# Scattering the routed experts' outputs to a node-ordered table, so that the final pass reads plain contiguous rows

## The chip, the cores and the metric

The kernel runs on one core of one Trainium2 chip. The metric is device time in microseconds (us) for one execution of the whole program; lower is better.

## What is computed

One layer of a graph network with 8192 nodes of 512 features: a normalisation, a message-passing sum over 139264 edges, a linear attention over all nodes, and then, on the normalised result, a mixture of experts. Only that last part is touched here:

```python
hs = gelu(einsum('td,nfd->ntf', t, sw1) + sb1)            # 2 shared experts
shared = einsum('ntf,ndf->td', hs, sw2) + sb2.sum(axis=0)
probs = softmax(t @ gate_w.T + gate_b)
top_v, top_i = top_k(probs, 2)                            # 2 of 8 routed experts per node
hr = gelu(einsum('td,efd->etf', t, rw1) + rb1)
oe = einsum('etf,efd->etd', hr, rw2) + rb2
routed = einsum('etd,te->td', oe, cw)                     # cw holds top_v at top_i
x = x + (shared + routed)
```

All values are float32. Each node has two choices, so there are 16384 pairs of node and choice. A routed expert works only on the pairs that chose it.

## The kernel before

The program is a chain of stages, each a block of its own in which every engine has a hand-written instruction stream; engines wait for one another by semaphores, and a stage starts when all engines have left the one before. The order of the work is the order of the streams; no planner sets it. The stages that matter here are the last three.

**Places** (`places_stage`, from line 1155). The pairs are sorted by expert into *slots*: each expert gets whole tiles of 128 slots, 136 tiles in all (`SLOT_TILES`), so some slots at the end of an expert's last tile stay empty. VectorE counts the pairs of each expert and writes to `T.spot` the slot of every pair (line 1264). Then, by 128 small matmuls of one-hot tables (line 1306), it inverts that list: `T.ids` holds for every slot the node that it serves, 0 for an empty one (line 1292). Beside it, the expert weights are loaded (lines 1216 to 1219), ScalarE rounds them to a high part, and GpSimd subtracts to get the low part (line 1210).

**Routed** (`routed_stage`, from line 1311). A loop over the 136 slot tiles, four to a turn of the hardware loop. GpSimd copies the tile's 128 node numbers to `idx_r` (line 1358), waits for its own copy, and starts an indirect DMA that gathers the 128 rows of 512 floats from `yn_dram` (line 1360; the trace calls the four landing buffers `w`, since they lie in the room of an older tile of that name). TensorE transposes the rows (line 1445), multiplies by the expert's first weights (line 1463), transposes the hidden layer (line 1452) and multiplies by the second (line 1473); ScalarE and VectorE move the results between. VectorE adds the second bias into one of four output buffers (line 1392; `ob` in the code, `dst_w` in the trace), and SyncE (SP) stores that buffer to `slots_dram`, whose rows stand in slot order, by a plain DMA of 256 KB (line 1349).

**Combine** (`combine_stage`, from line 1498). A loop over the 64 tiles of 128 nodes, with rings of four buffers. SP loads the tile's rows of `y_dram` (what the layer has so far) to `acc_c` (line 1522). GpSimd copies the tile's 2 x 128 slot numbers to `idx_c` (line 1530) and starts two indirect DMAs that gather the two chosen slots' rows to `rows_c` (line 1533). VectorE adds the summed bias (line 1546), then each choice times its probability (lines 1550 and 1554), and ScalarE's queue stores the result to `out` (line 1563). TensorE and ScalarE compute nothing here.

On GpSimd, `wait_apart` (line 64) is a wait that is followed by a semaphore increment, ahead of the indirect DMA that needs the index.

## Time and profile before

| what | value |
|---|---|
| median of three runs | 4978.0 us (4971.0 to 4986.0) |
| span of the profiled execution | 4973.2 us |
| its TensorE busy time | 3909.8 us (79%) |
| its VectorE, ScalarE, GpSimd busy time | 2389.1, 554.3, 2646.4 us |
| its DMA traffic | 602.8 MB, 121 GB/s over the span |
| routed stage, first slot tile's node numbers to last output | 4199.4 to 4730.5 us |
| combine stage, first load to the end | 4733.0 to 4973.2 us |

The profiled execution has no time beside its span; the median of the runs is 4.8 us above that span. Busy time counts compute and, on GpSimd, the making of indirect DMAs. The trace names the engines PE (TensorE), DVE (VectorE), ACT (ScalarE), POOL (GpSimd) and SP (SyncE); a name with a q is that engine's DMA queue.

### The profile page before, as it was taken

Reading aid. Unit: us, or ns where it says so; the run is one execution under the profiler, and the core shown is the slowest. Engines: PE = TensorE matmul, PEld = TensorE weight load, DVE = VectorE, ACT = ScalarE, POOL = GpSimd, SP = SyncE. Lnnn points to the kernel's source line nnn. Section 1 sums busy time; section 2 is a strip of 40 time slices with the busy share of each in tenths; the row PEclk is TensorE's granted clock in tenths of the full one; section 3 lists DMA queues with packets and bytes.
Section 4 is the critical chain, followed back from the end, with each engine's and each line's share of the span. In section 5 each row is a group of like instructions: output and inputs, shape, how many; then the busy total and the mean of one; then the engine's idle time right before and its main releaser. Section 6 shows DMA issues by size and latency. Waiting matters only on the chain. (4 is left out here: it accounts for less than half of the span.)

```text
span 4973.2 us, 53042 instructions
## 1 busy us (share of the span) xinstructions
PE 3909.8 (79%) x12281; PEld 1919.4 (39%) x12282; DVE 2389.1 (48%) x5007; ACT 554.3 (11%) x970; POOL 2646.4 (53%) x2956
## 2 busy tenths in 40 slices
PE   4878678687686765999989898999899986999900
PEld 1124344343343432333333333333455534888800
DVE  7864334334343313555555555555333338555555
ACT  5001111111111100000000000000111111333300
POOL 0047777777777714777777777777000003323266
PEclk7579889899898877999999999999899988999955
DMA  0021011111110108777777777777111121444388
GB/s 18 2 69 36 27 44 35 32 38 35 43 35 27 35 31 269 215 215 214 216 214 218 212 217 213 217 214 210 66 61 57 60 95 70 136 136 137 129 276 275
DMA packets 282210, 602.81 MB, mean 121 GB/s; under 512 B 70790, under 2 KB 108422, under 8 KB 279788
## 3 DMA queue, kind: packets, MB, share of 16 engines
q0 software_dynamic: 157568, 406.59, 28.1%
q1 hardware_dynamic: 115308, 178.29, 10.3%
q10 hardware_dynamic: 9216, 16.78, 0.9%
q14 instruction: 96, 0.79, 0.1%
q8 instruction: 22, 0.36, 0.0%
HBM read 479.84 MB, written 121.63 MB: 121 GB/s over the span
## 5 line engine op out<-in xcount | busy, mean ns | idle before, releaser
L858 POOL DMA_INDIRECT rows<-h_dram,idx x1216 | 1164.2, 957 | 437.3 <-issue 289.2
L942 PE MATMUL sums<-rows,onehot 128*128 128x512 f32 x2432 | 1212.3, 619 | 192.4 <-DMA rows<-h_dram,idx 136.3
L535 POOL DMA_INDIRECT recs_dram<-ring_r,ring_i x1088 | 1055.2, 970 | 349.0 <-issue 323.1
L942 PEld LDWEIGHTS sums<-rows,onehot 128*128 128x128 f32 x2432 | 405.6, 189 | 988.6 <-DMA rows<-h_dram,idx 450.7
L893 DVE TENSOR_TENSOR y<-y,sums 128x512 f32 x608 | 417.1, 686 | 683.3 <-PE sums L942 672.9
L875 DVE TENSOR_SCALAR onehot<-iota_f,dw 128x128 f32<-128x128 f32 x1226 | 370.6, 358 | 0.0
L725 PE MATMUL tr<-ident,qn 128*128 128x128 f32 x256 | 47.3, 345 | 326.8 <-DVE qT L642 326.8
L1014 POOL TENSOR_TENSOR rstd<-mv,half 128x4 f32<-128x4 f32 x16 | 16.1, 1009 | 522.3 <-DVE mv L1035 522.3
L1136 PE MATMUL up<-tT,w 128*128 128x512 f32 x512 | 255.3, 662 | 0.0
L1148 PE MATMUL down<-mix,hT 128*128 128x512 f32 x512 | 231.4, 596 | 5.9 <-ACT hT L1026 5.9
L1021 ACT ACTIVATE pr<-logit 128x32 f32<-128x32 f32 x16 | 3.7, 229 | 2064.0 <-DVE logit L1065 2064.0
L928 PE MATMUL o_ps<-mix,qT_sb 128*128 128x512 f32 x512 | 230.2, 592 | 0.0
L584 DVE TENSOR_SCALAR xn<-xin,mv,rstd 128x512 f32<-128x512 f32 x68 | 34.0, 558 | 404.7 <-POOL rstd L518 404.7
L706 PE MATMUL mm<-w_q,xnT 128*128 128x512 f32 x512 | 224.4, 597 | 0.8 <-DMA w_g<-in_w_gnn 0.8
L731 PE MATMUL mm<-w_g,xnT 128*128 128x512 f32 x512 | 224.5, 596 | 0.0
L718 PE MATMUL mm<-w_v,xnT 128*128 128x512 f32 x512 | 222.3, 592 | 0.0
L712 PE MATMUL mm<-xnT,w_k 128*128 128x512 f32 x512 | 222.3, 592 | 0.0
L1360 POOL DMA_INDIRECT w<-yn_dram,idx_r x136 | 132.2, 972 | 113.0 <-POOL idx_r L1358 108.4
L1358 POOL COPY idx_r<-ids 128x1 int32 (+1 forms) x136 | 24.8, 182 | 300.1 <-PE tr_r L1445 238.5
L1533 POOL DMA_INDIRECT rows_c<-slots_dram,idx_c x128 | 145.2, 1135 | 72.6 <-POOL idx_c L1530 51.8
L725 PEld LDWEIGHTS tr<-ident,qn 128*128 128x128 f32 x256 | 39.3, 180 | 339.2 <-DVE qT L642 309.6
L1136 PEld LDWEIGHTS up<-tT,w 128*128 128x128 f32 x512 | 108.5, 215 | 134.4 <-issue 134.4
(250 smaller groups left out, 5028.3 us busy)
## 6 DMA issues: line engine op xcount, KB each, us to landing
slots_dram<-dst_w SPq DMA_DIRECT2D x136, 256.0 KB, 2.0
rows<-h_dram,idx POOLq DMA_INDIRECT x1216, 3.7
xin<-in_x SPq DMA_DIRECT2D x17, 1024.0 KB, 7.0
recs_dram<-ring_r,ring_i POOLq DMA_INDIRECT x1088
qT_sb<-qT_dram SPq DMA_DIRECT2D x65, 256.0 KB, 4.2
qT_dram<-qT SPq DMA_DIRECT2D x16, 1024.0 KB, 5.1
h_dram<-h_sb POOLq DMA_DIRECT2D x16, 1024.0 KB, 4.8
y<-in_x SPq DMA_DIRECT2D x8, 2048.0 KB, 22.3
```

The costliest lines, as they stand in the source:

```text
L535: pool.indirect_dma_start(out=A["recs"][:, :], out_offset=bass.IndirectOffsetOnAxis(ap=ring_i[:, h, c:c + 1], axis=0), in_=ring_r[:, h, c, ...
L706: ins = nc.tensor.matmul(mm[:, a, :], xnT[:, u, k, a * P:(a + 1) * P], w_q[:, k, :], start=(k == 0), stop=(k == K - 1))
L712: ins = nc.tensor.matmul(mm[:, j, :], w_k[:, k, j * P:(j + 1) * P], xnT[:, u, k, :], start=(k == 0), stop=(k == K - 1))
L718: ins = nc.tensor.matmul(mm[:, a, :], xnT[:, u, k, a * P:(a + 1) * P], w_v[:, k, :], start=(k == 0), stop=(k == K - 1))
L731: ins = nc.tensor.matmul(mm[:, a, :], xnT[:, u, k, a * P:(a + 1) * P], w_g[:, k, :], start=(k == 0), stop=(k == K - 1))
L858: pool.indirect_dma_start(out=rows[:, slot, :], out_offset=None, in_=A["h"][:, :], in_offset=bass.IndirectOffsetOnAxis(ap=idx[:, u, c:c + ...
L875: ins = nc.vector.tensor_scalar(onehot[:, bank(s), h, :], T.iota_f[:, :], dw[:, slot, c:c + 1], dw[:, slot, CHUNKS + c:CHUNKS + c + 1], AL ...
L893: nc.vector.tensor_tensor(y[:, t, :], y[:, t, :], sums[:, bank(s), :], ALU.add).then_inc(S["n_y"], 1)
L928: ins = nc.tensor.matmul(o_ps[:, :], qT[:, i, k, :], T.mix[:, k, :], start=(k == 0), stop=(k == K - 1))
L942: ins = nc.tensor.matmul(sums[:, bank(s), :], onehot[:, bank(s), h, :], rows[:, slot, :], start=(h == 0), stop=(h == 1))
L1136: ins = nc.tensor.matmul(up[:, c, :], w1[:, e, k, c * P:(c + 1) * P], tT[:, u, k, :], start=(k == 0), stop=(k == K - 1))
L1148: ins = nc.tensor.matmul(down[:, a % 2, :], hT[:, e, c, a * P:(a + 1) * P], w2[:, e, c, :], start=(e == 0 and c == 0), stop=(e == SHARED - ...
```

## The change

Every routed row is written to the place where the final pass will want it. `slots_dram` becomes a table of 2 x 8192 rows ordered by node and choice, followed by 136 x 128 rows that nobody reads, one for each slot, where empty slots put their rows.

- Places: the inverted table now carries 2 x node + choice + 1 instead of the node, so that 0 marks an empty slot. From it VectorE makes two lists per slot: the node (for the gather) and the destination row (for the scatter).
- Routed: SP's plain store is gone. GpSimd copies both lists' columns, gathers tile j, then waits for the output of tile j - 5 and scatters it by an indirect DMA. A ring of eight index columns keeps them until then.
- Combine: GpSimd's stream is gone. SP loads, after each tile of `y_dram`, the tile's 128 x 2 rows as one plain DMA of 512 KB (4 KB a partition). VectorE's arithmetic is the same.
- To have enough semaphores, those of the first stage are cleared and freed after it, with a barrier of all engines.

```diff
@@ places_stage
-                nc.gpsimd.iota(node_i[:, :], pattern=[[P, TILES], [0, 2]], base=0, channel_multiplier=1).then_inc(S["consts"], 1)
+                nc.gpsimd.iota(node_i[:, :], pattern=[[2 * P, TILES], [1, 2]], base=1, channel_multiplier=2).then_inc(S["consts"], 1)
+                nc.gpsimd.iota(away_i[:, :], pattern=[[P, SLOT_TILES]], base=2 * N, channel_multiplier=1).then_inc(S["consts"], 1)
...
+                nc.vector.tensor_copy(away[:, :], away_i[:, :])
...
-                nc.vector.tensor_copy(T.ids[:, :], inv[:, 0:SLOT_TILES])
+                link(nc.vector.tensor_scalar(code[:, :], inv[:, 0:SLOT_TILES], -1.0, 0.0, ALU.add, ALU.max))
+                nc.vector.tensor_copy(code_i[:, :], code[:, :])
+                link(nc.vector.scalar_tensor_tensor(out=away[:, :], in0=inv[:, 0:SLOT_TILES], scalar=0.0, in1=away[:, :],
+                                                    op0=ALU.is_equal, op1=ALU.mult))
+                nc.vector.tensor_scalar(T.ids[:, :, 0], code_i[:, :], 1, None, ALU.arith_shift_right)
+                link(nc.vector.tensor_tensor(away[:, :], away[:, :], code[:, :], ALU.add))
+                nc.vector.tensor_copy(T.ids[:, :, 1], away[:, :])
@@ routed_stage
-            @block.sync
-            def _(sp):
-                for j, it, u in four(sp):
-                    sp.wait_ge(S["s_ob"], j + 1)
-                    sp.dma_start(o3[:, bass.ds(j, 1), :], ob[:, u:u + 1, :]).then_inc(S["s_st"][u], 16)
...
+                def fetch(j, slot, u, first, reused):
+                    if not first:
+                        pool.wait_ge(S["s_tr"], j - 3)
+                    if reused is not None:
+                        pool.wait_ge(S["s_st"][u], reused)
+                    nc.gpsimd.tensor_copy(idx[:, slot, :], T.ids[:, bass.ds(j, 1), :].rearrange("p o i -> p (o i)")).then_inc(S["s_idx"], 1)
+                    wait_apart(pool, S["pool_passed"], S["s_idx"], j + 1)
                     pool.indirect_dma_start(out=rows[:, u, :], out_offset=None, in_=A["yn"][:, :],
+                                            in_offset=bass.IndirectOffsetOnAxis(ap=idx[:, slot, 0:1], axis=0)).then_inc(S["s_rows"][u], 16)
+                def spread(k, slot):
+                    wait_apart(pool, S["pool_passed"], S["s_ob"], k + 1)
+                    pool.indirect_dma_start(out=A["slots"][:, :], out_offset=bass.IndirectOffsetOnAxis(ap=idx[:, slot, 1:2], axis=0),
+                                            in_=ob[:, slot % 4, :], in_offset=None).then_inc(S["s_st"][slot % 4], 16)
...
+                with pool.Fori(1, SLOT_TILES // RING) as it:
+                    for v in range(RING):
+                        fetch(it * RING + v, v, v % 4, False, it * 32 + 16 * (v // 4 - 1))
+                        spread(it * RING + v - LAG, (v - LAG) % RING)
@@ combine_stage
+        rows4 = A["slots"][0:2 * N, :].rearrange("(t p i) d -> p t i d", p=P, i=2)
...
                         sp.dma_start(acc[:, u:u + 1, :], y3[:, bass.ds(it * RING + u, 1), :]).then_inc(S["f_ld"][u], 16)
-            @block.gpsimd
-            def _(pool):
...
-                        for i in range(2):
-                            pool.indirect_dma_start(out=rows[:, u, i, :], out_offset=None, in_=A["slots"][:, :],
-                                                    in_offset=bass.IndirectOffsetOnAxis(ap=idx[:, u, i:i + 1], axis=0)).then_inc(S["gath"][u], 16)
+                        sp.dma_start(rows[:, u, :, :], rows4[:, bass.ds(it * RING + u, 1), :, :].rearrange("p o i d -> p (o i) d")).then_inc(S["f_rows"][u], 16)
@@ gps_layer
             ranks_stage(nc, A, T, S)
+            nc.clear_and_free_semaphores(ranking)
+            nc.all_engine_barrier()
             keys_stage(nc, A, T, S)
```

How this moves instructions is seen in three places. First GpSimd in the routed stage, two slot tiles inside its loop, before (`idx_r` is the index column, `w` the landing buffers):

```order
L1358 ISA
L1358 COPY idx_r<-ids 128x1
L67 REGISTER_ALU
L1360 DMA w<-yn_dram,idx_r 128x512
L1357 REGISTER_ALU
L1358 ISA
L1358 COPY idx_r<-ids 128x1
L67 REGISTER_ALU
L1360 DMA w<-yn_dram,idx_r 128x512
```

and with the change:

```order
L1366 ISA
L1366 COPY idx_r<-ids 128x2
L67 REGISTER_ALU
L1368 DMA w<-yn_dram,idx_r 128x512
L1374 DMA slots_dram<-dst_w,idx_r 33792x512
L1366 ISA
L1366 COPY idx_r<-ids 128x2
L67 REGISTER_ALU
L1368 DMA w<-yn_dram,idx_r 128x512
L1374 DMA slots_dram<-dst_w,idx_r 33792x512
```

Behind each gather there now stands a scatter of an earlier tile's output, and the next tile's copy and gather come after it.

Second SP in the combine stage, its loop before:

```order
L1522 ISA
L1522 DMA acc_c<-y_dram 128x512
L1521 REGISTER_ALU
L1522 ISA
L1522 DMA acc_c<-y_dram 128x512
```

and with the change:

```order
L1549 ISA
L1549 DMA acc_c<-y_dram 128x512
L1550 ISA
L1550 DMA rows_c<-slots_dram 128x1024
L1548 REGISTER_ALU
L1549 ISA
L1549 DMA acc_c<-y_dram 128x512
L1550 ISA
L1550 DMA rows_c<-slots_dram 128x1024
```

The tile's two chosen rows come as one load on SP's queue behind the load of `y_dram`, where GpSimd gathered them before.

Third VectorE at the end of the places stage, where one instruction (`L1292 CAST ids<-inv_p 128x136`) made the list of nodes; with the change:

```order
L1299 TENSOR_SCALAR code<-inv_p 128x136
L1300 CAST code_i<-code 128x136
L1301 SCALAR_TENSOR_TENSOR away<-inv_p,away 128x136
L1303 TENSOR_SCALAR ids<-code_i 128x136
L1304 TENSOR_TENSOR away<-away,code 128x136
L1305 CAST ids<-away 128x136
```

Six small instructions stand in place of one, and the routed stage starts behind them.

## Rows read from the trace of the kernel before

**Rows 1.** Busy time, clock, DMA share and GB/s by stretch: routed, then combine.
```profile
4190.00:4700.00 510.00, 470.94 (x3128) 407.78 (x3128) 288.87 (x551) 177.50 (x386) 154.68 (x268) 0.99 0.41 134
4733.00:4973.20 240.20, 0.00 (x0) 0.00 (x0) 135.69 (x193) 0.00 (x0) 159.84 (x192) 0.50 0.88 282
```

**Rows 2.** Groups by line, combine stage: count, busy us, mean ns, idle before, releasers.
```profile
L1533 POOL DMA_INDIRECT rows_c<-slots_dram,idx_c x128 | 145.2, 1135 | 72.6 <-POOL idx_c L1530 51.8 <-DVE res_c L1554 11.6 <-issue 9.3
L1550 DVE SCALAR_TENSOR_TENSOR acc_c<-rows_c,prob,acc_c 128x512 f32<-128x512 f32 x64 | 48.3, 755 | 86.9 <-DMA rows_c<-slots_dram,idx_c 86.9
L1554 DVE SCALAR_TENSOR_TENSOR res_c<-rows_c,prob,acc_c 128x512 f32<-128x512 f32 x64 | 48.1, 751 | 10.2 <-DVE acc_c L1550 3.6
L1546 DVE TENSOR_TENSOR acc_c<-acc_c,bias_c 128x512 f32<-128x512 f32 x64 | 43.9, 685 | 0.1
L1530 POOL COPY idx_c<-spot 128x2 int32 (+1 forms) x64 | 14.6, 229 | 25.4 <-POOLq L1344 25.1
```

**Rows 3.** Timeline of POOL in the combine stage: start us, us, instruction, [idle before].
```profile
4761.55 0.20 POOL L1530 COPY idx_c<-spot 128x2 int32 x1
4762.56 0.97 POOL L1533 DMA_INDIRECT rows_c<-slots_dram,idx_c  x1 [0.81 <-POOL idx_c L1530]
4763.84 0.95 POOL L1533 DMA_INDIRECT rows_c<-slots_dram,idx_c  x1 [0.30 <-issue]
...
4947.16 1.50 POOL L1533 DMA_INDIRECT rows_c<-slots_dram,idx_c  x1 [0.81 <-POOL idx_c L1530]
```

**Rows 4.** Timeline of DVE in the combine stage, a tile that waited for nothing.
```profile
4743.25 0.69 DVE L1546 TENSOR_TENSOR acc_c<-acc_c,bias_c 128x512 f32<-128x512 f32 x1
...
4745.43 0.68 DVE L1546 TENSOR_TENSOR acc_c<-acc_c,bias_c 128x512 f32<-128x512 f32 x1
```

**Rows 5.** DMA queues, 4760 to 4940 us (combine): packets, MB, share of 16 engines.
```profile
q0 software_dynamic: 8002, 26.22, 49.5%
q1 hardware_dynamic: 7208, 13.13, 23.1%
q10 hardware_dynamic: 7200, 13.11, 18.9%
```

**Rows 6.** DMA queues, 1880 to 1920 us: SP's 2 MB loads beside gathers.
```profile
q1 hardware_dynamic: 5817, 11.72, 78.9%
q0 software_dynamic: 1150, 3.74, 25.1%
```

**Rows 7.** DMA queues, 4090 to 4110 us: SP's weight loads, 4 KB and more a partition.
```profile
q1 hardware_dynamic: 2104, 8.24, 102.5%
```

**Rows 8.** Groups by line, routed stage.
```profile
L1360 POOL DMA_INDIRECT w<-yn_dram,idx_r x136 | 132.2, 972 | 113.0 <-POOL idx_r L1358 108.4 <-issue 4.6
L1358 POOL COPY idx_r<-ids 128x1 int32 (+1 forms) x136 | 24.8, 182 | 300.1 <-PE tr_r L1445 238.5 <-POOLq L1195 61.6
```

**Rows 9.** VectorE's outputs of the routed stage: ns, first and last start; below, a wait of PE.
```profile
L1392 DVE TENSOR_TENSOR dst_w<-down_r,b2r x136: 690/692/693, 4214.5 to 4729.8; 128x512 f32<-128x512 f32 x136
...
PE tr_r L1445 <- DMA w<-yn_dram,idx_r: 6.0, 2, 5.1
```

**Rows 10.** DMA issues: count, KB each, median us from issue to landing.
```profile
slots_dram<-dst_w SPq DMA_DIRECT2D x136, 256.0 KB, 2.0
...
w<-yn_dram,idx_r POOLq DMA_INDIRECT x136, 3.3
```

**Rows 11.** Timeline at stage ends: first stage, places (start and end), and the last tile.
```profile
296.46 0.73 DVE L246 CAST place_i<-raw 128x1088 int32<-128x1088 f32 x1
297.46 0.41 SPq L497 DMA_DIRECT2D xin<-in_x  x1
...
4086.09 0.24 POOL L1202 IOTA slot_i<- 128x136 int32 x1
...
4198.85 0.30 DVE L1292 CAST ids<-inv_p 128x136 int32<-128x136 f32 x1 [0.59 <-PE inv_p L1306]
...
4968.93 0.75 DVE L1550 SCALAR_TENSOR_TENSOR acc_c<-rows_c,prob,acc_c 128x512 f32<-128x512 f32 x1 [2.43 <-DMA rows_c<-slots_dram,idx_c]
```

More of the change, by code:

```diff
@@ L1181, in places_stage @@
         place = sb("place_f", [P, C])
+        spot = sb("spot", [P, C], I32)
         node_i = sb("node_i", [P, C], I32)
@@ L1186, in places_stage @@
         eof = sb("eof", [1, SLOT_TILES])
+        away_i = sb("away_i", [P, SLOT_TILES], I32)
+        away = sb("away", [P, SLOT_TILES])
+        code = sb("code", [P, SLOT_TILES])
+        code_i = sb("code_i", [P, SLOT_TILES], I32)
         part_i = sb("part_p", [P, 2, C], I32)
@@ L1263, in _ @@
                 link(nc.vector.reduce_sum(place[:, :], rank[:, :, :], AX.X))
[L1264 to L1266 removed]
+                link(nc.vector.tensor_copy(spot[:, :], place[:, :]))
+                nc.vector.tensor_scalar(part_i[:, 0, :], spot[:, :], P - 1, None, ALU.bitwise_and)
+                link(nc.vector.tensor_scalar(part_i[:, 1, :], spot[:, :], 7, None, ALU.arith_shift_right))
                 link(nc.vector.tensor_copy(part[:, :, :], part_i[:, :, :]))
@@ L1321, in routed_stage @@
         w1, w2, b1, b2 = (T.w1h, T.w1r), (T.w2h, T.w2r), T.b1r, T.b2r
-        idx = sb("idx_r", [P, 4], I32)
+        RING = 8
+        LAG = 5
+        idx = sb("idx_r", [P, RING, 2], I32)
         pre = sb("pre", [P, 2, FF])
@@ L1344, in routed_stage @@
         with nc.Block() as block:
-            @block.sync
-            def _(sp):
-                for j, it, u in four(sp):
-                    sp.wait_ge(S["s_ob"], j + 1)
-                    sp.dma_start(o3[:, bass.ds(j, 1), :], ob[:, u:u + 1, :]).then_inc(S["s_st"][u], 16)
-                for u in range(4):
-                    sp.wait_ge(S["s_st"][u], 16 * (SLOT_TILES // 4))
             @block.gpsimd
             def _(pool):
-                for j, it, u in four(pool):
-                    pool.wait_ge(S["s_tr"], it * 4 + u - 3 if not isinstance(it, int) or it else 0)
-                    nc.gpsimd.tensor_copy(idx[:, u:u + 1], T.ids[:, bass.ds(j, 1)]).then_inc(S["s_idx"], 1)
+                def fetch(j, slot, u, first, reused):
[4 more added lines that the diff above has]
+                    nc.gpsimd.tensor_copy(idx[:, slot, :], T.ids[:, bass.ds(j, 1), :].rearrange("p o i -> p (o i)")).then_inc(S["s_idx"], 1)
@@ new lines, in _ @@
+                for j in range(RING):
+                    fetch(j, j, j % 4, j < 4, None)
+                    if j >= LAG:
+                        spread(j - LAG, j - LAG)
+                with pool.Fori(1, SLOT_TILES // RING) as it:
+                    for v in range(RING):
+                        fetch(it * RING + v, v, v % 4, False, it * 32 + 16 * (v // 4 - 1))
+                        spread(it * RING + v - LAG, (v - LAG) % RING)
+                for k in range(SLOT_TILES - LAG, SLOT_TILES):
+                    spread(k, k % RING)
@@ L1363, in _ @@
+                for u in range(4):
+                    pool.wait_ge(S["s_st"][u], 16 * (SLOT_TILES // 4))
             @block.vector
@@ L1503, in combine_stage @@
         RING = 4
-        GATHERED = 16 * PAIRS * ((CHUNKS - 2) // GRING)
-        STORED = 16 * SLOT_TILES // 4
-        idx = sb("idx_c", [P, RING, 2], I32)
+        for name in ("f_rows", "f_st"):
+            S[name] = [ctx.enter_context(nc.semaphore(f"{name}{i}")) for i in range(RING)]
         rows = sb("rows_c", [P, RING, 2, D])
@@ L1522, in _ @@
                         sp.dma_start(acc[:, u:u + 1, :], y3[:, bass.ds(it * RING + u, 1), :]).then_inc(S["f_ld"][u], 16)
-            @block.gpsimd
-            def _(pool):
-                for it in turns(pool, TILES // RING):
-                    for u in range(RING):
-                        t = it * RING + u
-                        pool.wait_ge(S["f_acc"], t - 3 if not isinstance(it, int) or it else 0)
-                        nc.gpsimd.tensor_copy(idx[:, u, :], T.spot[:, bass.ds(t * 2, 2)]).then_inc(S["f_idx"], 1)
-                        wait_apart(pool, S["pool_passed"], S["f_idx"], t + 1)
-                        for i in range(2):
-                            pool.indirect_dma_start(out=rows[:, u, i, :], out_offset=None, in_=A["slots"][:, :],
-                                                    in_offset=bass.IndirectOffsetOnAxis(ap=idx[:, u, i:i + 1], axis=0)).then_inc(S["gath"][u], 16)
+                        sp.dma_start(rows[:, u, :, :], rows4[:, bass.ds(it * RING + u, 1), :, :].rearrange("p o i d -> p (o i) d")).then_inc(S["f_rows"][u], 16)
             @block.vector
@@ L1576, in gps_layer @@
     with ctx:
+        ranking = []
+        for name in "r_cnt r_cld r_part r_ast r_rank r_cps r_raw r_tr r_trfree r_hot r_tot r_start r_carry r_bound r_bfree r_rps r_place".split():
+            S[name] = nc.alloc_semaphore(name=name)
+            ranking.append(S[name])
         for name in ("dve_passed pool_passed linked e_load consts blank "
```

26 lines of the change are left out of this document (10 added, 16 removed).

## The prediction

> **What bounds the kernel now.** The change touches the last 775 of 4973 us, so I read those by stage first [rows 1]. In the routed stage TensorE is busy 471 of 510 us and the DMA engines 0.41 of the time: TensorE sets the pace. In the combine stage TensorE does nothing; the DMA engines are busy 0.88 of 240.2 us. Next I read that stage by lines [rows 2]. VectorE works 48.3 + 48.1 + 43.9 = 140 us and waits 86.9 us, all of it for the gathered rows. GpSimd has no slack: 145.2 + 72.6 of gathers with their waits and 14.6 of copies make 232.4 us, or 3.63 us for each of 64 tiles. Only 11.6 us of that is a wait for VectorE. The timeline shows the rest of a turn: copy 0.20, wait for the copy 0.81, gather 0.97, gap 0.30, gather 0.95, together 3.23 us when nothing resists; some gathers take 1.50 instead [rows 3]. VectorE alone would need 4745.43 - 4743.25 = 2.18 us for a tile [rows 4]. So two things stand close together in this stage: GpSimd's turn, and the DMA engines at about nine tenths. The change removes the first. What it is worth hangs on the second.
>
> **The combine stage, step by step.** Removed: 64 copies and 128 gathers on GpSimd. Added: 64 loads of 512 KB on SP. GpSimd's 3.63 us a tile is gone, and VectorE would allow 64 x 2.18 = 140 us, so the engines' DMA work is late next, and I price that.
>
> - Bytes: chosen rows 33.55 MB, rows of `y_dram` 16.78, bias 0.52, results 16.78: 67.6 MB, as before.
> - Engine time per MB now, as share x 16 x window / MB [rows 5]: gathers 0.495 x 2880 / 26.22 = 54.4 us, loads of SP 0.231 x 2880 / 13.13 = 50.7, stores 0.189 x 2880 / 13.11 = 41.5.
> - Loads elsewhere: when SP has several 2 MB loads queued and the shares of the queues add up to 104%, its loads cost 0.789 x 640 / 11.72 = 43.1 us per MB, and gathers that run beside them 43.0 [rows 6]. SP's weight loads, with at least 4 KB a partition, cost 1.025 x 320 / 8.24 = 39.8 [rows 7].
>
> So the time charged to a read falls when the queue behind it is deep. The trace does not show deep loads with stores beside them. The price of the new loads therefore lies between 39.8 [rows 7] and the 54.4 and 50.7 of this stage [rows 5]. I take 43.1: after the change SP has the loads of up to four tiles, 3 MB, in flight, and nothing but VectorE's progress holds them back, which is nearest to the queued loads of [rows 6]. Stores stay at 41.5. Sum: 50.85 MB x 43.1 = 2192, plus 16.78 x 41.5 = 696, is 2888 engine-us, over 16 engines 180.5 us. That is 2.8 us a tile, above VectorE's 2.18, so the DMA work sets the pace. A buffer's round trip at that pace may take 4 x 2.8 = 11.3 us; VectorE holds it 2.2 us, SP's two issues some 1 us, so 8 us are left for landing, and the queue stays filled. Ahead of the first bytes I put 2.0 us (the landing time of SP's 256 KB transfers in [rows 10]), and behind the last rows the present tail, 4973.2 - 4968.93 = 4.3 us [rows 11]. New stage: 180.5 + 2.0 + 4.3 = 186.8 us against 240.2: **-53.4 us**.
>
> The row of this stage says 0.88 of the DMA time is used already. The Trainium skill ("DMA: Bandwidth & Descriptors", section "Issuing engines are not separate DMA queues") says that transfers end up on the same 16 engines whichever engine starts them, and that starting them elsewhere saves only the starter's time. By that rule alone, with the packets' present prices, nothing but the idle tenth could be won; that is the first rival below.
>
> **The routed stage.** SP's 136 stores go, 136 scatters come to GpSimd, behind each gather. A slot tile takes TensorE's chain (4729.8 - 4214.5) / 135 = 3.82 us [rows 9]. GpSimd's new turn: copy 0.18 and gather 0.97 [rows 8], the wait for the copy 0.81 and the gap 0.30 ahead of the second DMA [rows 3], a scatter, which the trace does not show with 2 KB rows. I bound the scatter by 0.95 and 1.50, the shortest and the long gather of [rows 3], and take 0.97, since in this stage the DMA engines are at 0.41 and all gathers came out at 972 ns [rows 8]. Together 3.23 us, under 3.82.
>
> What is queued behind the wait for the output: the next tile's copy and gather. Gather j + 1 stands behind the scatter of tile j - 5, whose output VectorE finishes about as TensorE starts on tile j - 3. From there: gap 0.30, scatter 0.97, copy 0.18, wait 0.81, landing 3.3 [rows 10], 5.6 us in all; TensorE wants the rows as it starts on tile j, three tiles or 11.5 us later. It waited for gathered rows only twice before, 6.0 us, at the start [rows 9]. VectorE wants the output buffer back four tiles later, and the scatter has at least two of those, 7.6 us, to land. So I cost the body of the stage at nothing; the cover is TensorE's 3.82 us, and if GpSimd's turn passes that, each 0.1 us costs 13.6 us.
>
> At its end SP's last store started 0.0 us behind the output and landed 2.0 us on; a scatter starts 0.30 us behind and, with a gather's landing, takes 3.3 [rows 10]: **+1.6 us**.
>
> **The small edits.** Places: six instructions of at most 0.30 us (that of the one they replace [rows 11]) for one, all ahead of the first gather: +1.5. One more iota ahead of the wait for the constants: +0.2, as the one of [rows 11]; the copy of its result fits where VectorE waits for TensorE. Clearing semaphores and one barrier after the first stage: a change of stage costs 297.46 - 297.19 = 0.27 us [rows 11]; the clearing is not shown; between 0 and 3 us, and I take 1.0. Together **+2.7 us**.
>
> **Sum.** -53.4 + 1.6 + 2.7 = -49.1 us on the profiled span of 4973.2: 4924.1. The median of the runs stands 4.8 us above that span, so 4929.
>
> **Rivals.**
>
> *The engines keep their present prices.* GpSimd's turn only looked like the bound; reads beside stores cost 54.4 and 50.7 whatever queue they are on. For it: SP's plain loads in this very stage cost 50.7, not 43 [rows 5]. Against: that is at a share of 0.92, where the queue is not deep, and gathers cost 43 beside deep loads [rows 6]. Work: 33.55 x 54.4 + 17.3 x 50.7 + 696 = 3398, over 16 is 212.4 us, 31.9 more than I forecast: 4961. This is also where the skill's rule above would leave it.
>
> *GpSimd's turn passes TensorE's in the routed stage*, the rival on the slow side. If every scatter also pays a full 0.81 us to see the output ready and both DMAs take 1.50 [rows 3], a turn is 0.18 + 0.81 + 1.50 + 0.81 + 1.50 = 4.80 us, 0.98 over TensorE's: +133 us, 5062. The whole gain is gone at a turn of 3.82 + 49/136 = 4.18 us. Against: 1.50 appeared where the DMA engines were at 0.88; here they are at 0.41, and the bytes do not change.
>
> *The loads do not run ahead.* If a buffer's round trip rather than the engines sets the pace, for instance because the loads land later than 8 us without the engines being full, a tile could stay at 3.6 us, and only the added 4.3 us remain: 4982. Against: the present loads land in time for VectorE, which waits only for gathers [rows 2].
>
> **How the numbers follow.** Forecast 0.64, present prices 0.24, GpSimd's turn 0.06, loads not ahead 0.06. Low end: rows at 39.8 and the rest as taken give 173.6 us of work, 4922; the 104% of [rows 6] allows another 4%, 167 us, 4915; without the clearing 4914. High end: the first rival with its own +-5, 4965. Range 4913 to 4965; it leaves out both slow cases and the edges of the others, about 2 in 10. A measurement tells 0.3% from no change, 15 us: faster is under 4963. The forecast, 0.64, and 0.17 of the first rival's 0.24 are faster, 0.81; the other 0.07 of it and the third rival, 0.06, are the same, 0.13; the second, 0.06, is slower.
>
> **What the new profile would show.** Right: a combine stage near 187 us, DMA share 0.95 or more in its middle, SP's loads at about 43 us per MB, VectorE still waiting for rows, but less than 86.9 us; in the routed stage 3.8 us between outputs, GpSimd at about 3.2 us of turn and idle for the output, no new waits of TensorE's transposes for rows. Wrong: SP's loads at 50 or more per MB (first rival), outputs of the routed stage further apart with TensorE waiting for rows (second), or a combine stage whose DMA share falls while VectorE waits (third).

## The result, and the profile after

The changed kernel takes **4906.55 us** (median of four runs, 4902.64 to 4908.82) where the kernel before, beside it, takes 4975.27 (4971.04 to 4985.95): a ratio of 0.9859, with a 95% interval of 0.9843 to 0.9874. The forecast was 4929 with a range of 4913 to 4965, so the direction came as forecast, and the gain is 22 us larger than forecast and beyond the low end of the range. The profiled execution has a span of 4902.7 us against 4973.2, which is 70.5 less. The sections below account for those 70.5 us.

First, busy time by stretch, as in [rows 1]: the routed stage, the whole combine stage, and its steady part.

```profile
core 0: us, PE busy (x) PEld busy (x) DVE busy (x) ACT busy (x) POOL busy (x), PEclk, DMA share, GB/s
4190.00:4700.00 510.00, 473.14 (x3176) 408.36 (x3176) 294.89 (x566) 180.53 (x392) 285.91 (x397) 0.99 0.41 135
4731.57:4902.70 171.13, 0.00 (x0) 0.00 (x0) 135.53 (x193) 0.00 (x0) 0.00 (x0) 0.50 1.00 395
4760.00:4880.00 120.00, 0.00 (x0) 0.00 (x0) 99.03 (x142) 0.00 (x0) 0.00 (x0) 0.50 1.04 412
```

The combine stage is 171.1 us long where it was 240.2 [rows 1]: **-69.1 us**. The DMA share went from 0.88 to 1.00 over the stage, and GpSimd does nothing in it. In the routed stage GpSimd's busy time rose from 154.7 to 285.9 us, TensorE's is about as before.

Next the groups by line of VectorE in the combine stage, as in [rows 2]:

```profile
L1566 DVE SCALAR_TENSOR_TENSOR acc_c<-rows_c,prob,acc_c 128x512 f32<-128x512 f32 x64 | 48.1, 752 | 18.9 <-DMA rows_c<-slots_dram 18.2 <-DVE acc_c L1562 0.6
L1570 DVE SCALAR_TENSOR_TENSOR res_c<-rows_c,prob,acc_c 128x512 f32<-128x512 f32 x64 | 48.1, 751 | 8.8 <-DVE acc_c L1566 0.2
L1562 DVE TENSOR_TENSOR acc_c<-acc_c,bias_c 128x512 f32<-128x512 f32 x64 | 43.9, 685 | 0.1
```

Its work is the same to a tenth of a microsecond; its wait for rows fell from 86.9 to 18.2 us, spread over 58 waits of at most 0.6. Third the DMA queues over 120 us in the middle of the stage (packets, MB, share of 16 engines), as in [rows 5]:

```profile
q1 hardware_dynamic: 13592, 37.14, 77.3%
q10 hardware_dynamic: 6778, 12.34, 26.7%
```

The engine time per MB is share x 16 x window / MB: SP's loads cost 0.773 x 1920 / 37.14 = 40.0 engine-us per MB, the stores 0.267 x 1920 / 12.34 = 41.5. The shares add up to 104%, as they did in [rows 6].

The routed stage next: VectorE's outputs and the scatters (duration min/median/max, first and last start), as in [rows 9], then GpSimd's groups by line, as in [rows 8], then TensorE's wait for gathered rows (in all, times, longest).

```profile
L1419 DVE TENSOR_TENSOR dst_w<-down_r,b2r x136: 691/692/693, 4216.5 to 4721.9; 128x512 f32<-128x512 f32 x136
L1374 POOL DMA_INDIRECT slots_dram<-dst_w,idx_r x136: 969/994/1022, 4218.0 to 4723.4; - x136
```

```profile
L1374 POOL DMA_INDIRECT slots_dram<-dst_w,idx_r x136 | 135.3, 995 | 110.9 <-DVE dst_w L1419 47.7 <-PE tr_r L1472 31.6 <-issue 29.6
L1368 POOL DMA_INDIRECT w<-yn_dram,idx_r x136 | 133.7, 983 | 116.5 <-POOL idx_r L1366 103.6 <-issue 8.0 <-DVE dst_w L1419 4.9
L1366 POOL COPY idx_r<-ids 128x2 int32 (+1 forms) x136 | 27.0, 199 | 63.0 <-SPq L1358 62.9
```

```profile
PE tr_r L1472 <- DMA w<-yn_dram,idx_r: 7.5, 2, 6.3
```

From the first output to the last it now takes 505.4 us, where it took 515.3 [rows 9]: 3.743 us a tile for 3.817, **-9.9 us**. GpSimd is not the bound: it still waits 47.7 us for outputs and 31.6 us for TensorE, and TensorE waits twice for rows, at the start, as before.

The stage's end, in the timeline (start, us, instruction, idle before), with the bandwidth of 4722 to 4732 us in 40 slices, and the end of the program:

```profile
4721.85 0.69 DVE L1419 TENSOR_TENSOR dst_w<-down_r,b2r 128x512 f32<-128x512 f32 x1 [1.92 <-PE down_r L1500]
4723.36 0.97 POOL L1374 DMA_INDIRECT slots_dram<-dst_w,idx_r  x1 [1.97 <-DMA slots_dram<-dst_w,idx_r]
4731.57 0.33 SPq L1545 DMA_DIRECT2D bias_c<-in_sb  x1
...
4897.48 0.75 DVE L1566 SCALAR_TENSOR_TENSOR acc_c<-rows_c,prob,acc_c 128x512 f32<-128x512 f32 x1 [0.37 <-DMA rows_c<-slots_dram]
```

```profile
GB/s 377 410 148 0 0 0 0 0 0 0 0 213 344 410 82 0 0 0 0 0 0 0 0 0 0 0 0 0 0 0 0 0 0 0 0 0 0 0 0 0
```

From the end of the last output (4722.54) to SP's first load of the combine stage it is 9.0 us; it was 4733.03 - 4730.51 = 2.5. That is **+6.5 us**. The last scatter is made by 4724.33 and moves nothing after 4725.8, yet SP starts 5.8 us later than that. Nearly all of these 5.8 us are one instruction, named DRAIN, that stands at the end of every engine's stream of the stage. GpSimd's (count, duration min/median/max in ns, first and last start), with the change and before:

```profile
L1358 POOLq DRAIN  x1: 4966/4966/4966, 4726.4 to 4726.4; - x1
```

```profile
L1344 POOLq DRAIN  x1: 5047/5047/5047, 4706.8 to 4706.8; - x1
```

It takes 5 us either way. Before, GpSimd's last work was a gather, some 24 us ahead of the last output, and the DRAIN lay beside TensorE's last tiles; now it begins when GpSimd has seen the last scatter land, and the next stage waits for it.

The small edits show as a longer tail of the places stage and a wider gap behind the first stage:

```profile
296.99 0.73 DVE L246 CAST place_i<-raw 128x1088 int32<-128x1088 f32 x1
298.50 0.41 SPq L497 DMA_DIRECT2D xin<-in_x  x1
...
4199.34 0.30 DVE L1299 TENSOR_SCALAR code<-inv_p 128x136 f32<-128x136 f32 x1 [0.59 <-PE inv_p L1319]
...
4200.62 0.23 DVE L1305 CAST ids<-away 128x136 int32<-128x136 f32 x1
```

The gap after the first stage is 298.50 - 297.72 = 0.78 us (0.27 before), the six instructions take 4199.34 to 4200.85 (1.5 us for 0.3). The first output, with everything ahead of it, comes 4216.5 - 4214.5 = **+2.0 us** later [rows 9]; 0.5 of that (296.99 for 296.46 [rows 11]) stood ahead of the first edit. Sum: -69.1 - 9.9 + 6.5 + 2.0 = -70.5.

### The profile page after: what moved, and what is told of

It reads as the page before. It is cut to its first block and busy times, and to the rows that moved or that the text cites. A ratio compares the mean times of both kernels' runs of the same rounds, so it can differ in the third digit from the quotient of the medians.

```text
span 4902.7 us, 52545 instructions
## 1 busy us (share of the span) xinstructions
PE 3905.7 (80%) x12281; PEld 1914.5 (39%) x12282; DVE 2388.6 (49%) x5013; ACT 554.6 (11%) x970; POOL 2627.6 (54%) x2901
## 5 line engine op out<-in xcount | busy, mean ns | idle before, releaser
L1368 POOL DMA_INDIRECT w<-yn_dram,idx_r x136 | 133.7, 983 | 116.5 <-POOL idx_r L1366 103.6
L1374 POOL DMA_INDIRECT slots_dram<-dst_w,idx_r x136 | 135.3, 995 | 110.9 <-DVE dst_w L1419 47.7
```

## The experiments

Three questions: what made the combine stage so short, what made the routed loop faster, and what the end of the routed stage waits for. Each kernel had one run unless said, beside the kernel before on the same chip (4972.0 to 4980.2 us). Executions differ by several microseconds ahead of the places stage, where these experiments edit nothing, so I compare stages rather than totals.

### The combine stage

**The index copies of before, one for four tiles.** This is the kernel before; GpSimd's copies and its waits for them become fewer, the gathers stay. GpSimd's wait for VectorE becomes a `wait_apart`, which adds a semaphore increment a tile.

```diff
-                        pool.wait_ge(S["f_acc"], t - 3 if not isinstance(it, int) or it else 0)
-                        nc.gpsimd.tensor_copy(idx[:, u, :], T.spot[:, bass.ds(t * 2, 2)]).then_inc(S["f_idx"], 1)
-                        wait_apart(pool, S["pool_passed"], S["f_idx"], t + 1)
+                            if not isinstance(t, int) or t > 3:
+                                wait_apart(pool, S["pool_passed"], S["f_acc"], t - 3)
+                            if u == 0:
+                                nc.gpsimd.tensor_copy(idx[:, h, :], T.spot[:, bass.ds(t * 2, 2 * RING)]).then_inc(S["f_idx"], 1)
+                                wait_apart(pool, S["pool_passed"], S["f_idx"], it * 2 + h + 1)
```

> The kernel before, with one copy of slot numbers for four tiles in the combine stage: GpSimd's turn falls from 3.3 to about 2.8 us a tile when nothing resists, the gathers stay. If GpSimd's turn held the stage and reads get cheaper with a deeper queue: the stage falls from 240 towards 190 us and the gathers' price from 54 towards 43 us per MB. Rival (gathers keep their price of 54 and the engines fill up): the stage stays above 215 us, DMA share near 1.

4939.34 us; the stage takes 4731.60 to 4937.3, 205.7 us: -34.5 from before. The queues from 4760 to 4880 us, and the group of the gathers:

```profile
q0 software_dynamic: 6255, 20.51, 49.5%
q1 hardware_dynamic: 5489, 9.99, 26.2%
q10 hardware_dynamic: 5507, 10.02, 21.7%
```

```profile
L1536 POOL DMA_INDIRECT rows_c<-slots_dram,idx_c x128 | 142.9, 1116 | 48.4 <-issue 26.8 <-POOL idx_c L1533 13.0 <-DVE res_c L1557 8.6
```

GpSimd's wait for its copies fell from 51.8 us to 13.0, and the stage followed, though not all the way to the 190 us expected. The gathers' price fell with it, from 54.4 [rows 5] to 0.495 x 1920 / 20.51 = 46.3 engine-us per MB. So GpSimd's turn was the bound, and a share of 0.88 at the old prices was no measure of what the engines could do.

**Scatter kept, gathers kept.** The changed kernel, but the combine stage gathers its rows as before, now from the table in node order, so that they lie one behind the other.

```diff
-                        sp.dma_start(rows[:, u, :, :], rows4[:, bass.ds(it * RING + u, 1), :, :].rearrange("p o i d -> p (o i) d")).then_inc(S["f_rows"][u], 16)
...
+                            pool.indirect_dma_start(out=rows[:, u, i, :], out_offset=None, in_=A["slots"][0:2 * N, :],
+                                                    in_offset=bass.IndirectOffsetOnAxis(ap=idx[:, u, i:i + 1], axis=0)).then_inc(S["f_rows"][u], 16)
```

> The changed places and routed stages with the scatter; the combine stage gathers its rows by indirect DMAs from GpSimd as before, from the new table, in node order. If the gain of the combine stage is that of plain loads: combine stage 240 us again and gathers at about 54 us of engine time per MB, though their rows now lie side by side; rival (the order of the rows in memory made the reads cheap): gathers near 43 and the stage held by GpSimd's turn of 3.3 us, about 215 us. Routed stage 3.75 us between outputs as in the changed kernel if the stores' absence is the cause. Device time near 4976, or 4950 for the rival.

4971.44 us; the stage takes 238.8 us. The order of the rows in DRAM is worth next to nothing; the gain needs GpSimd out of the way.

**Two loads in place of one**, of 256 KB each with 2 KB a partition:

```diff
-                        sp.dma_start(rows[:, u, :, :], rows4[:, bass.ds(it * RING + u, 1), :, :].rearrange("p o i d -> p (o i) d")).then_inc(S["f_rows"][u], 16)
+                        for i in range(2):
+                            sp.dma_start(rows[:, u, i:i + 1, :], rows4[:, bass.ds(it * RING + u, 1), i, :]).then_inc(S["f_rows"][u], 16)
```

> The changed kernel with the 512 KB load of a tile's rows split in two of 256 KB, one for each choice: 2 KB a partition and row instead of 4 KB. Theory A (depth of the queue): loads at 40 to 42 us per MB still and a combine stage of 171 to 175 us. Rival (the 4 KB rows made the loads cheap, 40.0 against the 43.1 that I took from 2 KB rows): loads at 43 per MB and a combine stage of 180 us or more.

4902.76 us; the stage takes 4725.56 to 4901.1, 175.5 us, 4.4 more than with one load.

**Two tiles of loads in flight** in place of four:

```diff
-                        sp.wait_ge(S["f_acc"], it * RING + u - 3 if not isinstance(it, int) or it else 0)
+                        sp.wait_ge(S["f_acc"], it * RING + u - 1 if not isinstance(it, int) or it else max(0, u - 1))
```

> The changed kernel with loads of at most two tiles in flight in the combine stage instead of four. Theory A (the engine time charged to a read depends on how deep the queue behind it is): loads at 45 to 55 us per MB instead of 40.0, and a stage of 200 to 245 us. Rival (plain loads cost 40 whatever the depth): the loads keep 40 us per MB, and if the stage gets longer, the DMA share falls in proportion.

4962.39 us; the stage takes 231.0 us, so most of the gain is gone although GpSimd stays idle. Queues, 4760 to 4880 us, then VectorE's two waiting groups:

```profile
q1 hardware_dynamic: 9928, 27.05, 65.0%
q10 hardware_dynamic: 5038, 9.18, 19.9%
```

```profile
L1566 DVE SCALAR_TENSOR_TENSOR acc_c<-rows_c,prob,acc_c 128x512 f32<-128x512 f32 x64 | 48.1, 752 | 53.9 <-DMA rows_c<-slots_dram 53.9
...
L1562 DVE TENSOR_TENSOR acc_c<-acc_c,bias_c 128x512 f32<-128x512 f32 x64 | 44.2, 690 | 20.7 <-DMA acc_c<-y_dram 19.8
```

The same loads now cost 0.650 x 1920 / 27.05 = 46.1 engine-us per MB, VectorE waits 73.7 us for them, and the shares add up to 0.85. This is the third rival (loads not ahead), made to happen. Side by side, all from 4760 to 4880 us but the row of before (4760 to 4940):

| rows of the table come by | their price, engine-us per MB | shares, sum | GB/s | stage, us |
|---|---|---|---|---|
| gathers, before | 54.4 | 0.92 | 291 | 240.2 |
| gathers, rows in node order | 51.4 | 0.89 | 293 | 238.8 |
| gathers, a copy for four tiles | 46.3 | 0.97 | 338 | 205.7 |
| plain loads, two tiles in flight | 46.1 | 0.85 | 302 | 231.0 |
| plain loads of 2 KB rows, four tiles | 42.0 | 1.05 | 402 | 175.5 |
| plain loads of 4 KB rows, four tiles | 40.0 | 1.04 | 412 | 171.1 |

(Price of SP's queue where loads are plain, which also holds those of `y_dram`.) The stores stay at 41.5 to 41.9 in every row; it is the reads whose charged time follows how many of them wait.

### The routed loop

The loop repeats well. In the six executions that leave the changed loop as it is, it takes 505.4 to 506.1 us from the first output to the last; in the two of the loop before, 515.3 and 516.8. So a difference of 3 us in all, or 0.02 a tile, can be told.

**SP's plain stores back, without the scatter.** The changed kernel, but SP stores each output tile as before, in slot order.

```diff
+            def _(sp):
+                for j, it, u in four(sp):
+                    sp.wait_ge(S["s_ob"], j + 1)
+                    sp.dma_start(o3[:, bass.ds(j, 1), :], ob[:, u:u + 1, :]).then_inc(S["s_st"][u], 16)
...
-                    pool.indirect_dma_start(out=A["slots"][:, :], out_offset=bass.IndirectOffsetOnAxis(ap=idx[:, slot, 1:2], axis=0),
-                                            in_=ob[:, slot % 4, :], in_offset=None).then_inc(S["s_st"][slot % 4], 16)
```

> The changed kernel with SP's plain 256 KB stores back in the routed stage and no scatter; the combine stage loads as in the changed kernel. It leaves out the placing of the routed rows: the table stays in slot order. Theory A (the combine stage gains because plain loads with a deep queue cost less engine time per MB, whoever wrote the table): combine stage 171 us as in the changed kernel. Theory B (the routed stage's loop got faster because SP's stores are gone): 3.82 us between outputs, as before the change; rival C (the loop's time comes from where the code lies or from GpSimd's longer turn, not from the stores): near 3.75 if the stores are not the cause and the code's place is, 3.82 if it is GpSimd's turn. The gap from the last output to the first load of the combine stage: 2.5 us as before if GpSimd's scatter sets the 9.0 us of the changed kernel. Device time near 4909 under A and B (10 us more for the loop, 6.5 us less for the gap).

4904.96 us; the combine stage takes 171.3 us, the routed loop 3.812 us a tile, and 2.52 us lie between the last output and SP's first load. So the loop is back at the pace of before, the end is back too, and the two all but cancel: where the rows come from does not matter to the combine stage. Of each four intervals between outputs the first two are as in the changed kernel (3.57 and 3.30 us), the third and fourth are longer, 4.13 and 4.26 for 4.05 and 4.06. In the groups of VectorE, 4230 to 4700 us, that stands at one line; first the changed kernel, then this one:

```profile
L1413 DVE TENSOR_TENSOR pre<-up_r,b1r 128x256 f32<-128x256 f32 x125 | 53.1, 425 | 52.5 <-PE up_r L1490 52.5
```

```profile
L1409 DVE TENSOR_TENSOR pre<-up_r,b1r 128x256 f32<-128x256 f32 x123 | 52.2, 424 | 58.2 <-issue 36.1 <-PE up_r L1486 22.0
```

"issue" means that VectorE waited for nothing that the profile shows. With plain stores most of its wait there is of that kind. With scatters the row names none, but the wait is there all the same, once in each turn of four tiles. Here is one turn's of either kernel, first TensorE's matmuls and VectorE's wait for them in the changed kernel, then VectorE with plain stores:

```profile
4510.67 1.07 PE L1490 MATMUL up_r<-w1h,rT 128*128 x8
...
4512.74 0.42 DVE L1413 TENSOR_TENSOR pre<-up_r,b1r 128x256 f32<-128x256 f32 x1 [1.02 <-PE up_r L1490]
```

```profile
4500.52 0.42 DVE L1409 TENSOR_TENSOR pre<-up_r,b1r 128x256 f32<-128x256 f32 x1 [1.20 <-issue]
```

In the changed kernel the matmuls named end at 4511.74, a microsecond before VectorE goes on. So the wait is of the same kind in both, 1.02 us with scatters and 1.20 with plain stores. What fills it is shown at the end of this section.

**A plain store by GpSimd** in the scatter's place in its stream:

```diff
-                    pool.indirect_dma_start(out=A["slots"][:, :], out_offset=bass.IndirectOffsetOnAxis(ap=idx[:, slot, 1:2], axis=0),
-                                            in_=ob[:, slot % 4, :], in_offset=None).then_inc(S["s_st"][slot % 4], 16)
+                    pool.dma_start(o3[:, bass.ds(k, 1), :], ob[:, slot % 4:slot % 4 + 1, :]).then_inc(S["s_st"][slot % 4], 16)
```

> The changed kernel with GpSimd's scatter replaced by a plain store of the same 256 KB from GpSimd, at the same place of its stream. It leaves out the placing of the routed rows: the table stays in slot order. Theory B (the routed loop is slower when SP stores, whatever the destination): 3.74 us between outputs, as in the changed kernel. Rival (scattering itself, other than contiguous stores, is what made the loop faster): 3.81. Gap from the last output to the first load of the combine stage: 9.0 us again if it comes from GpSimd's queue having work in flight as the stage ends; nearer 2.5 us if only an indirect DMA has it.

4917.95 us; 3.855 us a tile, and 8.4 us at the end (4736.63 to 4745.00). The pace is not that of the scatters: plain stores slow the loop whichever engine issues them.

**SP's loop with its waits, storing nothing**, beside the scatters:

```diff
+            def _(sp):
+                for j, it, u in four(sp):
+                    wait_apart(sp, S["dve_passed"], S["s_ob"], j + 1)
```

> The changed kernel with SP running the same loop over the 136 outputs as before the change, with its waits, but no stores. If SP's stores themselves slow TensorE's loop: 3.74 us between outputs, as without the loop. Rival (SP's instruction stream, a fifth engine in a loop, is what costs): 3.81, with the fourth interval of each four at 4.25 us or more instead of 4.06.

4905.49 us; 3.753 us a tile. A loop on SP costs next to nothing by itself.

**Scatter to consecutive rows.** The indirect DMA stays, its destinations come in slot order:

```diff
-                nc.vector.tensor_copy(T.ids[:, :, 1], away[:, :])
+                nc.vector.tensor_copy(T.ids[:, :, 1], away_i[:, :])
```

> The changed kernel whose scatter's row numbers are the slot's own number: an indirect DMA with consecutive destinations. It leaves out the placing of the routed rows. If consecutive destinations (256 KB in one piece of the table) are what slows the routed loop with plain stores: 3.81 to 3.86 us between outputs, as with the plain stores of SP and of GpSimd. Rival (it is the kind of DMA, plain or indirect): 3.74.

4903.77 us; 3.748 us a tile. Neither do the destinations matter; what is left is plain or indirect.

**A plain store of 8 bytes** for every tile, beside the scatters:

```diff
+                    sp.wait_ge(S["s_ob"], j + 1)
+                    sp.dma_start(mark[bass.ds(j, 1), :], T.prob[0:1, 0, :]).then_inc(S["s_mark"], 16)
```

> The changed kernel, with the scatters kept, and beside them SP stores 8 bytes for every slot tile, as the output is ready, from a table that nobody changes, to a row of a scratch table at an address that follows from the loop's counter. The result is unchanged. Theory A (issuing a plain store whose address is worked out from the loop's counter, whatever its bytes, slows the loop's head): outputs 3.80 to 3.83 us apart, the third and fourth of four intervals at about 4.1 and 4.25. Theory B (it is the 256 KB that the plain store moves): 3.74 to 3.75 us apart, as in the changed kernel, where SP ran the loop and stored nothing.

4904.15 us; 3.745 us a tile. Theory A falls: issuing the store costs the loop nothing. Plain stores of 256 KB to constant addresses gave no result.

**A plain store of 256 KB** for every tile, from a table that nobody changes, beside the scatters:

```diff
+                    sp.wait_ge(S["s_ob"], j + 1)
+                    sp.dma_start(mark[:, bass.ds(j, 1), :], b2[:, 0:1, :]).then_inc(S["s_mark"], 16)
```

> The changed kernel with its scatters kept, and beside them SP stores 256 KB for every slot tile, as the output is ready, by a plain store at a running address to a scratch table that nobody reads; the bytes come from a bias table that nobody changes. The result is unchanged. Theory B (a plain transfer of 256 KB at that moment slows the loop's head): 3.80 to 3.85 us between outputs, 8 to 14 us more in all, and the third and fourth of four intervals at 4.1 and 4.25 or more. Rival (the transfer itself does not matter; what the loop gained comes from the output buffers being read later or given back in another way): 3.74 to 3.76 us, as in the changed kernel.

4932.15 us; 3.947 us a tile, the third interval 4.59 us. The span is 27.8 us longer than the changed kernel's, 27.5 of it between the first output and the last. Again the groups of VectorE, 4230 to 4700 us:

```profile
L1422 DVE TENSOR_TENSOR pre<-up_r,b1r 128x256 f32<-128x256 f32 x119 | 50.5, 425 | 60.7 <-PE up_r L1499 30.8 <-issue 29.8
```

The wait named "issue" is back, and the pace lost 0.20 us a tile where theory B expected 0.06 to 0.11. So a plain transfer of 256 KB at this place slows the loop, and the store's issue, issuing engine or destination do not explain it. A third *indirect* transfer for each tile was not tried, so it isn't shown that an indirect one is free; three transfers in place of two are a second difference of this run.

**Where the time goes.** TensorE's and VectorE's streams read the number of a tile's expert from SBUF into a register (`value_load`; the trace calls it TENSOR_LOAD, and PEldq and DVEq are the two engines' streams). In each turn of four tiles they do so five times: twice at the turn's head, where VectorE's stand just ahead of the wait seen above, and once at each of the other tiles. TensorE's, 4230 to 4700 us (count, duration min/median/max in ns): the kernel before, the changed kernel, GpSimd's plain stores, the added 256 KB:

```profile
L1456 PEldq TENSOR_LOAD <-expert_of x154: 297/307/579, 4231.4 to 4699.3; - x154
```

```profile
L1483 PEldq TENSOR_LOAD <-expert_of x156: 296/301/317, 4232.8 to 4699.6; - x156
```

```profile
L1483 PEldq TENSOR_LOAD <-expert_of x151: 297/542/592, 4232.3 to 4698.0; - x151
```

```profile
L1492 PEldq TENSOR_LOAD <-expert_of x149: 296/312/904, 4230.5 to 4699.6; - x149
```

With scatters such a read takes 0.30 us, and TensorE's stay at that (at most 0.32) beside the plain stores of 8 bytes. With plain stores of 256 KB many take longer: over 0.35 us are 62 of TensorE's 154 in the kernel before, 87 of 151 with GpSimd's plain stores, 64 of 149 with the added ones, and none in the changed kernel. In the kernel before each of the 62 lies between the issue of a plain store and its landing; in the changed kernel 154 of the 156 lie so beside a scatter and none is longer. It is the reads at the turn's head that SP's stores meet: VectorE's first one there takes 0.58 us in the kernel before, 0.48 with SP's plain stores back and 0.30 in the changed kernel, and TensorE's two take 0.56 and 0.37, again 0.56 and 0.37, and twice 0.30. A turn of four tiles lost 4 x (3.817 - 3.743) = 0.30 us to SP's stores, about as much as one such read is longer.

So the traces put what SP's stores cost at two engines' register reads. It is read from where and when the long reads stand; a loop that gets the numbers in another way was not run. And why a plain transfer holds the reads up and an indirect one of the same bytes does not, the runs don't show.

### The end of the routed stage

**SP waits for the last scatters** in place of GpSimd:

```diff
+            @block.sync
+            def _(sp):
                 for u in range(4):
-                    pool.wait_ge(S["s_st"][u], 16 * (SLOT_TILES // 4))
+                    sp.wait_ge(S["s_st"][u], 16 * (SLOT_TILES // 4))
```

> The changed kernel with the wait for the last scatters taken from GpSimd and given to SP. If the 9.0 us gap at the routed stage's end is the waiting for the data to land and be seen on GpSimd: the gap falls by 2 us or more, towards 5 to 7 us. Rival (GpSimd cannot leave a stage sooner after its last indirect DMA, whoever waits): 9.0 us still, or the 2 us between the DMA's start and its landing less, 7 us.

4898.02 us. The last output, the last scatter and the first load of the combine stage:

```profile
4717.66 0.69 DVE L1422 TENSOR_TENSOR dst_w<-down_r,b2r 128x512 f32<-128x512 f32 x1 [1.91 <-PE down_r L1503]
4719.17 0.97 POOL L1374 DMA_INDIRECT slots_dram<-dst_w,idx_r  x1 [1.96 <-DVE dst_w L1422]
4725.36 0.33 SPq L1548 DMA_DIRECT2D bias_c<-in_sb  x1
```

The end takes 7.0 us in place of 9.0, so some 2 us were GpSimd's own wait for the landing. Most of the rest is GpSimd's DRAIN:

```profile
L1358 POOLq DRAIN  x1: 6160/6160/6160, 4719.0 to 4719.0; - x1
```

It ends at 4725.1, 5.0 us after the last scatter is made (4720.14), and SP's first load follows at once. Behind a plain store of GpSimd (8.4 us at the end, above) the DRAIN takes 4.97 us too; with the last stores on SP it is over before the last output, and the gap is 2.5. What GpSimd does in a DRAIN the profile doesn't show.

**The first loads of the combine stage ahead of its start.** The same kernel, and SP loads the bias and the first four tiles of `y_dram` in the routed stage, to room that is free then. Five rounds.

```diff
+                sp.dma_start(T.bias_c[:, :, :], A["sb2"].rearrange("(o e) d -> o e d", o=1).broadcast_to([P, SHARED, D])).then_inc(S["f_par"], 16)
+                for u in range(4):
+                    sp.dma_start(T.acc_c[:, u:u + 1, :], A["y1"].rearrange("(t p) d -> p t d", p=P)[:, u:u + 1, :]).then_inc(S["f_ld"][u], 16)
```

> The changed kernel with SP waiting for the last scatters, as in the run before, and with SP loading the bias and the first four tiles of the node rows in the routed stage, where it is idle, into room that is free by then. 1.6 MB less stand in the combine stage, which at 412 GB/s is 3.8 us; with the 6 us of the moved wait: 4895 us, 11 us under the changed kernel. If the routed loop suffers from the extra loads, or the combine stage's start is held by something else: 4898 or more.

Median 4902.38 us (4897.23 to 4907.57), a ratio of 0.9849 to the kernel before (0.9836 to 0.9863), whose interval overlaps that of the changed kernel; the 4895 us expected did not come. From the start of the places stage to the end the changed kernel takes 816.0 us, the one with SP's wait 814.6, this one 814.0. Two effects nearly cancel in that. From the end of the last output to the end of the program it is 175.0 us, for 178.1 with SP's wait alone: 3.1 of the 3.8 us expected from 1.6 MB less are won there. But those loads start as the routed stage begins, and TensorE gets its first gathered rows later (7.5 us in two waits in the changed kernel):

```profile
PE tr_r L1478 <- DMA w<-yn_dram,idx_r: 9.6, 1, 9.6
```

From the first gather to the first transpose it takes 6.7 us, for 3.4 in the changed kernel. Loads that start later in the routed stage were not tried.

## Why the prediction was right or wrong, step by step

**What bounds the combine stage: right.** GpSimd's turn was the bound and the DMA engines stood next to it. One copy for four tiles gave half of the stage's gain (34.5 of 69.1 us) with every gather still in place; plain loads gave the other half.

**The price of the reads: the step that failed most.** The sum took 43.1 engine-us per MB, from [rows 6], and let 16 engines give 16 us of charged time in each microsecond. Measured: 40.0, next to the 39.8 of [rows 7], at a sum of shares of 1.04, which [rows 6] had shown. Of the 15.7 us that the stage is shorter than forecast, 50.85 x 3.1 / 16 = 9.9 are the price and 170.6 - 170.6 / 1.04 = 6.6 the full share; the tail took back 0.9 (4902.7 - 4897.48 = 5.2 for 4.3), and 0.1 is left over. The row was chosen by the depth of the queue alone, and the size of the pieces was passed over: the loads of [rows 6] come in 2 KB (11.72 MB in 5817 packets), two thirds of the new loads' bytes in 4 KB, as those of [rows 7]. With all of them in 2 KB the run with two loads has 42.0, so 2.0 of the 3.1 go with the pieces. The text had both numbers, 39.8 and 1.04, at the low end of its range. Size was off, not mechanism: SP ran ahead (its row loads took a median of 7.7 us to land, within the 8 us that the prediction left for them), and the engines' work set the pace.

**The stores at 41.5: right**, measured 41.5.

**The routed body at nothing: wrong, by 9.9 us.** The cover held as argued. GpSimd's turn is copy, wait, gather and scatter with their gaps, (27.0 + 103.6 + 133.7 + 135.3 + 29.6 + 8.0) / 136 = 3.21 us, where 3.23 was forecast, and TensorE's transposes wait for rows no more often than before. But the step costed only what GpSimd gains in work. That SP's 136 plain stores were themselves slowing the loop was not looked for: its price was taken as nothing because a store lies beside other work. The experiments show that a plain transfer of 256 KB there has a price, and the traces where it seems to be paid: in TensorE's and VectorE's register reads, up to 0.58 us beside such a store for 0.30. Why such a store holds them up is open.

**The end of the routed stage: +1.6 forecast, +6.5 measured.** The sum priced the landing of a scatter; 2 us of the gap are that. It left out GpSimd's DRAIN of 5 us, which was hidden while GpSimd's last work was a gather and stands ahead of the next stage now that it is the last scatter.

**The small edits: +2.7 forecast, +2.0 measured**, with the clearing and its barrier at about 0.5 us (0.78 for 0.27) where 1.0 was taken, and the six instructions at 1.2 us more where 1.5 was taken. The difference between executions ahead of the first edit, 0.5 us, is as large as what is left.

**Together:** -15.7 for the combine stage, -9.9 for the routed body, +4.9 for the end and -0.7 for the small edits make -21.4 us, from the forecast span of 4924.1 to 4902.7. The end erred the other way, so by luck the total missed by less than the first two terms did.

**Rivals.** *Present prices* (4961) fell: the price of a read changed with its queue, 54.4 to 40.0. The rule of the Trainium skill ("DMA: Bandwidth & Descriptors", section "Issuing engines are not separate DMA queues") is borne out in that all transfers share the 16 engines, since loads and stores together fill them; what it says of the starter's time, that it is usually small beside the transfer, did not hold here: starting took GpSimd 3.2 us and more for 512 KB, which at 54.4 engine-us per MB are 1.8 us for 16 engines, and that was the bound. *GpSimd's turn passes TensorE's* (5062) fell by the 3.21 us above, with scatters of 0.97 to 1.02 us. *Loads not ahead* (4982) did not happen with four tiles in flight and did with two.

**The range.** Its low end, 167 us of work with 2.0 and 4.3 around it, had nearly the measured combine stage (173.3 for 171.1). What lay below it was the routed loop, to which the text gave no range on the fast side.

## What to carry to other kernels

A DMA share near 0.9 does not mean that a tenth is left to win: the charged time of a read falls as more of them wait (46.1 engine-us per MB with two tiles in flight, 40.0 with four), so ask first which engine starts the transfers and how long its turn is, and take the price from a stretch whose queue is as deep, and whose pieces are as large, as yours will be. Before rebuilding a data layout, try the cheap cut at the starter's turn: one index copy for four tiles gave half the gain of the combine stage. Give a range also to a term that you cost at nothing, in both directions: removing work that seemed hidden was worth 9.9 us here. And when a stage's last work moves to another engine, look at what that engine does on leaving the stage: GpSimd's DRAIN was free before and cost 5 us after.

## What the runs showed of the hardware that was not expected

- One core moved 412 GB/s, loads and stores together, for the whole of the steady combine stage. The Trainium skill ("DMA: Bandwidth & Descriptors", section "Specifications") gives about 358 GB/s as a core's share of HBM and 435 GB/s as the ceiling of the SBUF side; the run stands above the first and under the second, on a chip on which one core works.
- Splitting a load of 4 KB a partition into two of 2 KB cost 42.0 engine-us per MB for 40.0.
- A plain store of 256 KB for each tile slowed a loop whose DMA share was near 0.4, by 0.07 us a tile in place of a scatter and by 0.20 beside one; 8 bytes cost nothing. Beside such stores an engine's read of a register from SBUF took up to 0.6 us (up to 1.0 with three transfers a tile), and 0.30, but for single reads, beside indirect ones of the same bytes.
- GpSimd's DRAIN at the end of the routed stage took 5 us, counted from the landing or the making of its last DMA, plain or indirect. When GpSimd issues the stage's last DMA, the next stage starts 7 to 9 us after the last output; when SP does, 2.5 us.
